# Longer transform runs on TensorE, and more one-hot units on ScalarE, in a recommendation tower

### What is the reference?

```python
e = stack([tbl_f[ids[:, f]] for f in range(40)], axis=1)        # 2048 x 40 x 32, float32
vi, vj = e[:, I, :], e[:, J, :]                                 # the 780 pairs of fields, i < j
z = einsum('bke,kef,bkf->bk', vi, W, vj)                        # W: 780 x 32 x 32
h = concatenate([z, dense_ctx], axis=1)                         # 2048 x 796
h = maximum(h @ W_top1 + b_top1, 0)                             # 512 wide
h = maximum(h @ W_top2 + b_top2, 0)                             # 256 wide
y = h @ W_top3                                                  # 2048 x 1
```

### What does the change do?

TensorE's program goes, from the sixth quad on, by runs of one and a half quads: the first run of three quads transforms a quad and the first half of the next, the second run transforms the other half and the third quad. Reductions, MLP steps and look-ups follow the transforms of a run. An MLP step between the quads is done as four matmuls of 32 output columns instead of one of 128. The plan of steps and units over the quads is made anew for these runs. In the second chunk's look-ups ScalarE makes 24 of the 32 one-hot units (three of four; before, two of three) and VectorE 8. The waits of the gathers follow a planned time of each run, computed with new constants.

```diff
-def batches(t, steps):
...
-CYCLES = [(0,)] + [(at, at + 1) for at in range(1, TOTAL - 1, 2)] + [(TOTAL - 1,)]
+RUNS_FROM = 5
+def first_of_three(at):
+    return (at - RUNS_FROM) % 3 == 0
+CYCLES = [(0,)] + [(at, at + 1) for at in range(1, RUNS_FROM, 2)]
+for three in range(RUNS_FROM, TOTAL, 3):
+    CYCLES += [(three,), tuple(range(three + 1, min(three + 3, TOTAL)))]
...
+        cycles = [cycle[0] for cycle in CYCLES if t * QUADS <= cycle[0] < (t + 1) * QUADS]
+        spare = cycles[-6:-1]
+        if t < CHUNKS - 1 and first_of_three(cycles[0]):
+            cycles = cycles[1:]
+        free = iter(cycles)
         hots = [h for h, (t_, _) in enumerate(HOTS) if t_ == t + 1]
-        twos = range(t * QUADS + 1, (t + 1) * QUADS, 2)
-
-
-        blocks = []
-        for batch in steps:
-            blocks.append(batch)
-            if batch[-1][2] == 0 and batch[-1][3] < len(hots) and batch[-1][4] == KT - 1:
-                blocks += [(hots[batch[-1][3]], u) for u in range(0, UNITS, FIRST_UNITS)]
-        assert len(blocks) <= len(twos)
-        for at, block in zip(twos, blocks):
-            if isinstance(block, tuple):
-                h, u = block
-                for unit in range(u, u + FIRST_UNITS):
-                    sides[at + (unit - u) // 2].append(("hot", h, unit))
-            else:
-                sides[at] += block
-    for k, n in enumerate(EARLY_AT):
-        sides[(CHUNKS - 1) * QUADS + n].append(("mlp", CHUNKS - 1, 0, 0, k))
+        for layer, m in [(layer, m) for layer, (_, outs) in enumerate(LAYERS) for m in range(outs)]:
+            steps = [("mlp", t - 1) + step for step in MLP_STEPS if step[:2] == (layer, m)]
+            runs_left = 4
+            while steps:
+                at = next(free)
+                runs_left -= 1
+                if layer > 0:
+                    count = 2 if t < CHUNKS - 1 and (first_of_three(at) or layer == 2) else 1
+                elif t < CHUNKS - 1:
+                    count = 3 if first_of_three(at) else 2
+                else:
+                    count = 2 if first_of_three(at) or len(steps) - 1 > 2 * runs_left else 1
+                sides[at] += steps[:count]
+                steps = steps[count:]
+            if layer == 0 and m < len(hots):
+                units = [("hot", hots[m], u) for u in range(UNITS)]
+                while units:
+                    at = next(free)
+                    count = 3 if first_of_three(at) else 2
+                    sides[at] += units[:count]
+                    units = units[count:]
+    for k, at in enumerate(spare):
+        sides[at].append(("mlp", CHUNKS - 1, 0, 0, k))
...
-    return [g > 1 and u == 5, ((h - HOT_COUNT[0]) * UNITS + u) % 3 > 0, u % 2 == 0][min(t, 2)]
+    return [g > 1 and u == 5, u % 4 > 0, u % 2 == 0][min(t, 2)]
...
-MADE_AHEAD = (8, 5, 7, 4, 6, 3, 5, 1)
+MADE_AHEAD = (8, 5, 6, 4, 5, 4, 5, 1)
...
+                looked_up = [h for quad in cycle for h, u, part in LOOK_UPS[quad] if (u, part) == (UNITS - 1, PARTS_OF - 1)]
+                if at < RUNS_FROM or not first_of_three(at):
+                    drain_sums(at - 1)
                 drain_tiles(steps_of(at))
-                drain_sums(at - 1)
+                for h in looked_up:
+                    drain_hot(h)
+                if at >= RUNS_FROM and first_of_three(at):
+                    drain_sums(at - 1)
                 if len(cycle) == 2:
                     drain_sums(at)
-                for kind, *step in [item for quad in cycle for item in SIDES[quad]]:
-                    if kind == "hot" and step[1] == UNITS - 1:
-                        drain_hot(step[0])
                 for unit in units:
                     if HOTS[unit[0]][0] > 1:
                         make_unit(*unit)
...
-            def transform(at):
+            def transform(at, halves=(0, 1)):
                 t, n = divmod(at, QUADS)
-                if t == 0 and n in [a for a, _ in LOADS]:
-                    pe.wait_ge(w_loaded[[a for a, _ in LOADS].index(n)], 16)
-                groups_there(pe, t, n)
-                for half in range(2):
+                if 0 in halves:
+                    if t == 0 and n in [a for a, _ in LOADS]:
+                        pe.wait_ge(w_loaded[[a for a, _ in LOADS].index(n)], 16)
+                    groups_there(pe, t, n)
+                for half in halves:
 
...
-                    last = pe.matmul(banks[out_tile], [w1s, w2s][layer][:, k, m * PART:(m + 1) * PART],
-                                     [zs[:, t % 2, k, :], h1s[:, k % M1, :]][layer], start=k == 0, stop=end)
+                    whole = banks is last_banks
+                    for c in range(1 if whole else Q):
+                        cols = slice(0, PART) if whole else slice(EMB * c, EMB * (c + 1))
+                        last = pe.matmul(banks[out_tile][cols, :], [w1s, w2s][layer][:, k, m * PART:(m + 1) * PART][:, cols],
+                                         [zs[:, t % 2, k, :], h1s[:, k % M1, :]][layer], start=k == 0, stop=end)
...
-                together = len(steps) > 0
-                transform(at)
-                if not together and at > 0:
+                if at < RUNS_FROM:
+                    transform(at)
+                    if at > 0:
+                        reduce(at - 1)
+                    look_ups(at)
+                    if len(cycle) == 2:
+                        transform(at + 1)
+                        reduce(at)
+                        look_ups(at + 1)
+                    continue
+
+                if first_of_three(at):
+                    transform(at)
+                    if at + 1 < TOTAL:
+                        transform(at + 1, (0,))
+                else:
+                    transform(at, (1,))
+                    if len(cycle) == 2:
+                        transform(at + 1)
                     reduce(at - 1)
                 for _, t, layer, m, k in steps:
                     mlp(t, between_banks, layer, m, k)
-                look_ups(at)
-                if len(cycle) == 2:
-                    transform(at + 1)
-                if together:
+                for quad in cycle:
+                    look_ups(quad)
+                if first_of_three(at):
                     reduce(at - 1)
-                if len(cycle) == 2:
+                elif len(cycle) == 2:
                     reduce(at)
-                    look_ups(at + 1)
             reduce(TOTAL - 1)
```

More of the change, by code:

```diff
@@ L122 @@
 SPLITS = [(g, part) for g in range(HOT_GROUPS) for part in range(PARTS_OF - 1)]
-def batches(t, steps):
[L128 to L135, removed]
-        else:
-            starts = [0] + list(range(len(tile) % 2 + 2, len(tile) - 1, 2))
-        made += [tile[a:b] for a, b in zip(starts, starts[1:] + [len(tile)])]
-    return made
-CYCLES = [(0,)] + [(at, at + 1) for at in range(1, TOTAL - 1, 2)] + [(TOTAL - 1,)]
+RUNS_FROM = 5
[4 more added lines that the diff above has]
+    CYCLES += [(three,), tuple(range(three + 1, min(three + 3, TOTAL)))]
 def plan_sides():
@@ L160, in plan_sides @@
     for t in range(1, CHUNKS):
-        steps = batches(t, [("mlp", t - 1) + step for step in MLP_STEPS])
-        hots = [h for h, (t_, _) in enumerate(HOTS) if t_ == t + 1]
-        twos = range(t * QUADS + 1, (t + 1) * QUADS, 2)
-        blocks = []
-        for batch in steps:
-            blocks.append(batch)
-            if batch[-1][2] == 0 and batch[-1][3] < len(hots) and batch[-1][4] == KT - 1:
-                blocks += [(hots[batch[-1][3]], u) for u in range(0, UNITS, FIRST_UNITS)]
-        assert len(blocks) <= len(twos)
@@ L181, in plan_sides @@
+    for k, at in enumerate(spare):
+        sides[at].append(("mlp", CHUNKS - 1, 0, 0, k))
     return sides
 UNITS_FROM = 7
-EARLY_AT = (41, 41, 43, 45, 47)
 SIDES = plan_sides()
@@ L208 @@
 LOOK_UPS = plan_look_ups()
-EARLY = [("mlp", CHUNKS - 1, 0, 0, k) for k in range(len(EARLY_AT))]
+EARLY = [("mlp", CHUNKS - 1, 0, 0, k) for k in range(5)]
 def by_scalar(h, u):
     t, g = HOTS[h]
-    return [g > 1 and u == 5, ((h - HOT_COUNT[0]) * UNITS + u) % 3 > 0, u % 2 == 0][min(t, 2)]
+    return [g > 1 and u == 5, u % 4 > 0, u % 2 == 0][min(t, 2)]
 def made_until(h, u, scalar):
     return sum(by_scalar(h_, u_) == scalar for h_ in range(len(HOTS)) for u_ in range(UNITS) if (h_, u_) <= (h, u))
-MADE_AHEAD = (8, 5, 7, 4, 6, 3, 5, 1)
+MADE_AHEAD = (8, 5, 6, 4, 5, 4, 5, 1)
 MAKES = {at: [] for at in range(TOTAL)}
@@ L247, in use_of @@
     return ("hot", item[1]) if item[0] == "hot" else ("mlp", item[1], mlp_out(item[2], item[3]))
+STEPS_FROM = min(at for at in SIDES if steps_of(at))
 USES = list(dict.fromkeys([("hot", 0), ("hot", 1)] + [use_of(item) for at in SIDES for item in SIDES[at]]))
@@ L270 @@
 TWO_WORK, STEP_WORK, UNIT_WORK, PRODUCT_WORK = 4.25, 0.86, 0.62, 1.15
+RUN_WORK, SUM_WORK = 1.68, 0.86
 FIRST_AHEAD, LAST_AHEAD = 23, 6
@@ L278, in plan_work @@
     for cycle in CYCLES:
[L279 to L283, removed]
+        at = cycle[0]
```

(12 more changed lines are left out.)

### What did one profiled run look like?

The page is one execution under the profiler, slowest core; times in us unless marked ns, Lnnn a source line. Parts: engine busy times, 40 slices in busy tenths (PEclk is TensorE's granted clock), DMA queues, the critical chain, the costliest instruction groups (busy, mean ns, idle before and its releaser), DMA issues.

```text
span 660.2 us, 11627 instructions
## 1 busy us (share of the span) xinstructions
PE 639.7 (97%) x5024; PEld 200.7 (30%) x5024; DVE 537.0 (81%) x515; ACT 255.4 (39%) x190; POOL 390.2 (59%) x407
## 2 busy tenths in 40 slices
PE   3889999999999999999999999999999999999998
PEld 1333323232233333333233333332222322222233
DVE  5999999999888978888878888878887888878800
ACT  3657688776555555451073737300000000000002
POOL 5777767776656666665666666666656666650000
PEclk9999999999999999999999999999999999999999
DMA  8923303033113012103220202002202202001000
GB/s 282 346 87 94 94 13 93 14 91 92 46 29 92 12 45 60 44 13 94 56 62 12 60 13 59 14 13 59 60 16 56 60 12 58 13 11 49 1 0 0
DMA packets 26594, 38.33 MB, mean 58 GB/s; under 512 B 9312, under 2 KB 15856, under 8 KB 26416
## 3 DMA queue, kind: packets, MB, share of 16 engines
q1 hardware_dynamic: 13712, 31.02, 14.3%
q0 software_dynamic: 12800, 6.58, 5.8%
q10 hardware_dynamic: 32, 0.01, 0.0%
HBM read 22.62 MB, written 0.01 MB: 34 GB/s over the span
## 4 chain that ended last, share of the span: by engine, by line
PE 95%; ACT 1%; DVE 1%; DMA 1%; issue 0%; DVEq 0%; SPq 0%; ACTq 0%
PE tps L729 34%; PE zps L751 29%; PE mlp_ps L802 17%; PE mlp_ps L782 12%; PE tps L802 4%; DMA zs<-in_hot_table 1%; DVE prods L707 1%; ACT eT L579 0%; PE zps L738 0%; ACT parts L553 0%; ACT eT L572 0%; DVE zs L642 0%; PE mlp_ps L807 0%; DVE hot L650 0%; DVEq L329 0%
## 5 line engine op out<-in xcount | busy, mean ns | idle before, releaser
L707 DVE TENSOR_TENSOR prods<-tps,eT 128x1024 f32<-128x1024 f32 x400 | 468.5, 1217 | 84.5 <-PE tps L729 82.2
L514 POOL DMA_INDIRECT rows<-in_table,idx x400 | 389.5, 974 | 200.9 <-DVE prods L707 116.1
L729 PE MATMUL tps<-eT,weights 32*128 32x512 f32 x1600 | 238.2, 640 | 2.2 <-ACT eT L579 2.2
L751 PE MATMUL zps<-prods,select 128*32 128x512 f32 x1600 | 201.1, 601 | 1.0 <-DVE prods L707 0.5
L729 PEld LDWEIGHTS tps<-eT,weights 32*128 32x128 f32 x1600 | 69.7, 182 | 135.2 <-DVE prods L707 84.5
L782 PE MATMUL mlp_ps<-hot,parts 128*32 128x512 bf16 x1440 | 94.8, 387 | 14.5 <-DVE hot L650 11.1
L564 ACT ACTIVATE hot<-hot,ones 128x2048 bf16<-128x2048 bf16 x51 | 102.1, 2002 | 1.7
L561 ACT ACTIVATE hot<-ids,minus_code 128x2048 bf16<-128x2048 int16 x51 | 101.5, 1990 | 0.0
L802 PE MATMUL mlp_ps<-zs,w1s 128*128 128x512 f32 x182 | 89.9, 617 | 0.0
L751 PEld LDWEIGHTS zps<-prods,select 128*32 128x32 f32 x1600 | 37.6, 108 | 145.6 <-issue 80.2
L530 ACT ACTIVATE zs<-zps 128x512 f32<-128x512 f32 x28 | 16.7, 597 | 151.4 <-PE zps L751 151.4
(11 more groups left out here) (29 smaller groups left out, 49.1 us busy)
## 6 DMA issues: line engine op xcount, KB each, us to landing
ids<-in_hot_ids SPq DMA_DIRECT2D x15, 512.0 KB, 4.1
eT<-eT SPq DMA_DIRECT2D x38, 192.0 KB
rows<-in_table,idx POOLq DMA_INDIRECT x400
eT<-eT SPq DMA_DIRECT2D x38, 128.0 KB
eT<-eT SPq DMA_DIRECT2D x38, 64.0 KB
zs<-in_hot_table SPq DMA_DIRECT2D x4, 512.0 KB, 8.4
w1s<-in_w SPq DMA_DIRECT2D x1, 1792.0 KB
weights<-in_wt SPq DMA_DIRECT2D x1, 960.0 KB, 9.3
```

The costliest lines, as they stand in the source:

```text
L514: pool.indirect_dma_start(rows[:, k % ROW_SLOTS, m * EMB:(m + 1) * EMB], None, table, bass.IndirectOffsetOnAxis(ap=idx[:, g, t, m:m + 1], ...
L707: dve.tensor_tensor(prods[:, at % PROD_SLOTS, 2 * half:2 * half + 2, :], tps[:, (2 * at + half) % PAIR_BANKS, :, :], tiles, ALU.mult).then ...
L729: last = pe.matmul(tps[:, (2 * at + half) % PAIR_BANKS, bank, :], weights[part, n, :], eT[part, slot_of(t, g), :], start=True, stop=True)
L751: last = pe.matmul(zps[EMB * r:EMB * (r + 1), :], select[:, off:off + EMB], prods[:, at % PROD_SLOTS, bank, :], start=kt < KT - 1 and slot ...
```

### What were the times without the change?

| what | value |
|---|---|
| median of 3 runs | 661.97 us (661.61 to 662.39) |
| profiled execution | 662.03 us, its span 660.2 us |
| TensorE matmuls | 639.7 us busy, 97% |
| VectorE | 537.0 us busy, 81% |
| ScalarE | 255.4 us busy, 39% |
| GpSimd | 390.2 us busy, 59% |
| TensorE's granted clock | full speed in all 40 slices |
| products on VectorE (L707) | 400, mean 1217 ns |
| one-hot unit on VectorE (L650) | 69, mean 747 ns |
| one-hot unit on ScalarE (L561 and L564) | 51, mean 1990 and 2002 ns |
| 500 to 640 us | VectorE busy 108.15 us, of 140 |

### What happened to the run time?

New time over old: 1.0576, so slower.

The changed kernel took 700.69 us (median of 10 runs, 699.56 to 705.95), the kernel before 662.88 us in the same runs. The ratio is 1.0576, with a 95% interval of 1.0552 to 1.0601: 5.8% slower, 37.8 us, where 641 us had been forecast.

A forecast was written before the change was run, and what follows sets the result against it. TensorE was taken to set the pace outside the first chunk, VectorE within it. About 20 us saved in the last three chunks plus 3 us in the first made 23; less 2 us for holdups gave 641 us, range 633 to 651.

The forecast's parts named there:

- the step that failed: Transform runs: eight records last 1.07 us, 0.21 us of it entry; four records need 0.43 us.
- The saving from fewer mode changes: Last three chunks: fewer transform entries (0.21 us) and narrow-column exits (0.13) save 6.5 to 7 us each, about 20 us.
- The 0.2 us ascribed to the MLP's own entry: MLP steps between quads: two take 1.92 us, 0.2 us over; column strips should cost 0.86 us a step without it.
- VectorE leaves room: Second chunk: VectorE, busy 130.80 of 158 us before, would be 87% full at 151 us.
- 2 us off: Whole kernel: allowance for runs where VectorE's three products (about 3.5 us) or a drain queued on ScalarE hold PE up.
- forecast to gain 3 us: First chunk, VectorE's: three one-hot units fewer leave VectorE (2.2 us); steadier feeding may fill part of its 4 us idle.
- ScalarE's 12 us more: First chunk: ScalarE's added work fits beside its 56.78 of 80 us busy.
- such a drain: A drain queued behind a 4 us one-hot unit on ScalarE holds PE up; counted within the 2 us taken off.
- The way to slower that I named: Three product banks refilled per run; PE waits at 133 runs, 0.1 us each beyond saved entries: about 675 us; slower 0.06.

### Why was the prediction wrong?

**The main cause: half a quad costs TensorE as much as a whole one.** The new run transforms a whole quad and one half. The forecast gave the lone half no cost beyond its records: eight records took 1.07 us, of which 0.21 us was entry, and every four records were taken to need 0.43 us, so twelve would take about 1.5 us. They took 1.91 us. This is the step that failed. A quad's four matmuls lie on four different strips of 32 rows and run side by side, 0.86 us for all. A half has two, on two strips, and each still needs its 0.86 us, while the other two strips stand idle. Leaving out one of the two matmuls of every lone half (130 of them) left the time at 700.9 us; narrowing both to 256 columns, which removes just as much work, made the run 1.49 us and the kernel 680.4 us. So the lone halves' excess is worth 20.3 us of the 37.8 us lost when all else is as changed. With VectorE's products at half width, so that TensorE sets the pace, it is worth 688.1 - 639.4 = 48.7 us, since fewer other waits take the saving back. The Trainium skill ("TensorE: Matmul & The Clock Gate", section "Why this matters for your kernels") says that a single matmul of 32 rows takes as long as one of 128 and that the gain lies in running tiles side by side. The traces agree: the lone half added 0.84 us with two such matmuls and no less with one, and an MLP step of 128 rows takes 0.86 us beside its entry.

**The saving from fewer mode changes was right where it was argued.** I had forecast 6.5 to 7 us in each of the last three chunks, from 0.21 us on entering a transform run and 0.13 us on leaving the narrow-column work. With the lone halves narrowed and VectorE's products halved, those three chunks were 20.5 us shorter than in the kernel before with its products halved too, 6.8 us each on average. That is the saving of longer runs and column strips together; no run takes it apart. The Trainium skill ("TensorEngine Tiling (Array Packing)", section "Key Properties") says that a change of tiling mode drains the engine; the 0.1 to 0.2 us at each boundary fit that. The 0.2 us ascribed to the MLP's own entry was mislabelled: column strips alone in the kernel before saved 3.3 us (659.15 us against 662.48), a third of what an entry at each group of steps would have given, since most of that time is the return to a transform.

**"VectorE leaves room", with 2 us off for it, was wrong by more than ten times.** Its mean load, 130.80 of 158 us, was taken for slack. But a run fills all three pairs of banks at once, in about 1.5 us, and nothing more comes until the next run, which starts 3 to 5 us after this one. VectorE, 3.5 us of products a run, waits for the first half (1.61 us in one run), and TensorE soon after waits for its third pair (0.67 us of idle, transforms of 3.33 us). With the lone halves narrowed, and so at the price that I had assumed for them, the kernel took 680.4 us, not 641, and halving VectorE's products took another 41.0 us off, against 11.2 us in the kernel before: some 30 us more, where I had allowed 2. The last three chunks, which were to save 20 us, were then only 1.7 us shorter than before. That the bunching and not the total of VectorE's work is what costs is my reading of these two differences and of the waits; no run spreads the fills and leaves the rest alone. In the kernel as changed this does not add up: TensorE was made so slow that VectorE's part is 12.6 us, nearly as before. So the two causes overlap. Either one alone would have made the forecast wrong: with the lone halves narrowed the change was still 18 us slower than before.

**The first chunk was forecast to gain 3 us and lost 19.** I read it as VectorE's chunk, since VectorE was busy 95% of the time from 35 to 115 us, and expected TensorE's costs to matter little. But TensorE was busy 97% of the same time, and in the kernel before the products at half width ended that chunk only 4.7 us earlier. After the change it ended at 192.8 us; with the lone halves narrowed alone at 193.4, with the products halved alone at 186.6, with both at 178.9, and in the kernel before at 173.7 us. So here the 30 lone halves cost nothing that their removal alone gives back: other waits and lost clock take its place. One part is ScalarE's three more one-hot units: with its share put back alone the kernel took 695.8 us, 4.9 us less. I had said that ScalarE's 12 us more fit, which they did by busy time; what failed was the order, since a drain stood behind a 4 us unit, TensorE waited 2.88 us for it and then worked at half clock for some 7 us. I had allowed for such a drain, but inside the 2 us. Even with lone halves narrowed and products halved the chunk was 9.9 us longer than in the kernel before with its products halved; TensorE's waits were then 10.4 us against 3.4, most of them for ScalarE, and its clock 0.96 to 0.97 against 1.00. Which part of the new order makes these waits was not tested.

**The way to slower that I named** was the refill of all three pairs of banks at each run. I gave slower a chance of 0.06. This way exists, and where the lone halves are narrow it costs more than forecast, but it was not what decided: with half-width products, which remove most of those waits, the changed kernel was still 36.7 us slower than the kernel before (688.07 against 651.42).

### What carries over to other kernels?

When small matmuls share the array, price them by rounds of strips, not by records or columns: a round that fills two of four strips costs a full round, so cut the work at whole rounds. Before merging producer runs, draw how long the consumer is left without a full buffer and how long the producer then waits for the last one; a mean load of 83% is no slack for bursts that fill every buffer. And look at what stands ahead of a short drain that frees a bank: here it was a 4 us unit on the same engine. Putting the drain first is the natural next try; it was not run.

### What did the runs show of the hardware that I had not expected?

- Two 32-row matmuls of 512 float32 columns added 0.84 us to a transform run; four of them, on four strips, cost 0.86 us; one instead of two saved nothing (700.92 against 700.69 us), and half the columns saved 0.42 us a run.
- A return from 128-column float32 matmuls to 32-row ones cost 0.2 us, from 32-column ones 0.13 us; between MLP steps, look-ups and reductions that all use 32 columns hardly anything (a step 0.86 to 0.89 us).
- One wait of 2.88 us on TensorE was followed by about 7 us at half the granted clock, in a kernel otherwise at full clock; with a wait of 0.70 us at the same place, and fewer units on ScalarE, the clock did not fall.
